# Graph layer sums: 175 of 625 edge groups counted in place of 125, in rings of 18 gathered and 7 counted groups

### What does this kernel compute?

```python
dst = minimum((12500 * uniform(400000) ** 2.0).astype(int32), 99999)   # then sorted, src permuted with it
def sage_conv(x, src, dst, W_l, b_l, W_r, n):
    agg = segment_sum(x[src], dst, n);  cnt = segment_sum(ones, dst, n)
    return (agg / maximum(cnt, 1.0)[:, None]) @ W_l.T + b_l + x @ W_r.T
x = layernorm(x + sage_conv(relu(sage_conv(x, ...)), ...))
# attention: 4 heads of 16
Q, K, V = x @ Wq.T + bq, x @ Wk.T + bk, x @ Wv.T + bv;  Ee = edge_attr @ We.T + be
score = exp(clip((K[src] * Q[dst] * 0.25 * Ee).sum(-1), -5, 5))
out = layernorm(x + segment_sum(V[src] * score, dst, n))
```

### What does the change do?

The counted groups become 175: 125 with one window of ten nodes, as before, and fifty with two windows of ten nodes each, counted one window after the other with the same place one-hots. A ring is 18 gathered and 7 counted groups, nine windows, and a pass has 25 rings as before. The counts of the five single windows and those of the four others are kept and multiplied by the node rows apart (98 blocks each), so this part has twice as many products as before. The gathered rows have six slots in place of five, GpSimd may still start a group once the group four before it has been summed; the gathered groups' one-hots have three buffers in place of four and are made one group ahead in place of two; the sums of three groups are added at a time in place of two; a further block of a group is multiplied behind the next group's sum. The edge attribute tiles stand in successive groups of the ring, where before one group in four had none in the first pass. The sources of the counted groups are loaded for each ring anew. The attention pass is as before.

```diff
-SUM_SLOTS = SLOTS - 1
+SUM_RING = 18
+ONE, TWO = 5, 2
+SUM_SLOTS = 6
+HOTS = 3
+SET = 3
 BEHIND = 2
-FREE = SLOTS - 1
+FREE = SUM_SLOTS - 2
...
-    GC = TURNS
+    COUNTED = ONE + TWO
+    G1, G2 = ONE * BIG, TWO * BIG
+    GC = G1 + G2
     GS = G - GC
-    SUM_RING = SUBS * SUM_SLOTS
-    ROWS = SUBS * W
+    WINDOWS = (ONE, 2 * TWO)
+    ROWS = tuple(n * W for n in WINDOWS)
...
-        ps_main = [bank[:, half * (D + 1):(half + 1) * (D + 1)] for bank in (ps_sum, ps_q) for half in range(2)]
+        ps_main = [bank[:, i * (D + 1):(i + 1) * (D + 1)] for bank in (ps_sum, ps_q) for i in range(SET)]
...
-        ps_rows = ps_kv[0:ROWS, 0:D + 1]
+        ps_rows = (ps_hot32[0:ROWS[0], D + 1:2 * (D + 1)], ps_kv[0:ROWS[1], 0:D + 1])
+        ps_row_sums = ps_hot32[:, 2 * (D + 1):(2 + ONE) * (D + 1)].rearrange("p (s f) -> p s f", s=ONE)
...
-        tiles_at = {}
-        for s in range(SUBS):
-            for k in range(K):
-                tiles_at.setdefault(3 * s + (1 if k < 2 else 2), []).append((s, k))
-        copied_at = {3 * s + 4: s for s in range(SUBS)}
-        beyond_at = {3 * s + SLOTS: s for s in range(SUBS)}
-        first_rows = 3 * SUBS + 1
-        spread = SUM_RING - 1 - first_rows
-        blocks_at = {first_rows + i: (i * NB // spread, (i + 1) * NB // spread) for i in range(spread)}
+        window_list = [(c, 0) for c in range(ONE)] + [(ONE + c, second) for c in range(TWO) for second in range(2)]
+        windows_at = {3 * (w // 2) + 2 * (w % 2): w for w in range(len(window_list))}
+        copied_at = {at + 1: w for at, w in windows_at.items()}
+        beyond_at = {SUM_SLOTS + c: c for c in range(COUNTED)}
+        blocks_at = {9: (0, 0, NB), 14: (1, 0, 33), 15: (1, 33, 66), 16: (1, 66, NB)}
+        row_hots_at, row_sums_at = {12: 0, 15: 1}, {13: 0, 16: 1}
+        assert max(windows_at) + 2 <= 14 and windows_at[6] == ONE - 1 and max(beyond_at) + BEHIND < SUM_RING
+        turned_at = {EE_A: {i: i for i in range(SUBS * EE_A)}, EE_B: {i * 3 // 2: i for i in range(SUBS * EE_B)}}
+        SOURCES = ((0, 10), (10, SUM_RING))
...
+                    if j == 0 and more_sums:
+                        sp.wait_ge(p.number, T * NUMBERS + NUMBERS)
+                        hold(sp)
+                        load_counted(ring)
+                    if j in (2, 4):
+                        part = j // 2 - 1
+                        sp.wait_ge(p.summed, T * SUM_RING + (SOURCES[part][1] + FREE))
+                        hold(sp)
+                        if more_sums:
+                            load_sources(part, ring, 2 * (phase * BIG + rings) + part)
...
+                def gather_group(at, u):
+                    for k in range(K):
+                        row_gather(into[:, u, k, 0:width], src_ids[:, at, k:k + 1], p.got[u])
+                def sum_ring(T, first_slots_free):
+                    for at in range(SUM_RING):
+                        for part, (first, _) in enumerate(SOURCES):
+                            if at == first:
+                                pool.wait_ge(ids_in, T * (16 * 2) + 16 * (phase * BIG * 2 + part + 1))
+                        if not (first_slots_free and at < SUM_SLOTS):
+                            pool.wait_ge(through, T * SUM_RING + at + 1)
+                            hold(pool)
+                        gather_group(at, at % SUM_SLOTS)
+                        if at in beyond_at:
+                            if first_slots_free and at == min(beyond_at):
+                                pool.wait_ge(table_ready, 1)
+                            beyond_windows(T, beyond_at[at])
...
+                def count_window(T, w):
+                    for k in range(K):
+                        pe.wait_ge(p.pair_hot, T * (len(window_list) * K) + (w * K + k + 1))
+                        for half, bank in enumerate(ps_counts):
+                            if k == 0:
+                                pe.wait_ge(p.copied, T * (2 * len(window_list)) + (2 * w + half + 1))
+                            mm = nc.tensor.matmul(bank, place_hot[:, k, :], pair_hot[:, k, half * HALF * W:(half + 1) * HALF * W],
+                                                  start=(k == 0), stop=(k == K - 1))
+                        mm.then_inc(p.counted, 1)
...
+                def sum_first_windows(T, i):
+                    pe.wait_ge(p.row_hot, T * 3 + (i + 1))
+                    for s in range(ONE):
+                        mm = nc.tensor.matmul(ps_row_sums[:, s, 0:width], row_hot[0:ROWS[0], s, :], rows[0:ROWS[0], 0, 0:width], start=True, stop=True)
+                    mm.then_inc(p.row_summed, 1)
...
+                    for chunk in range(0, SUM_RING, SUM_SLOTS):
+                        words = sum_words(ENG.PE, T, chunk - 1, SUM_SLOTS + 1)
                         for u in range(SUM_SLOTS):
-                            at = j * SUM_SLOTS + u
-                            before, first, more = words[u]
-                            g = t * SUM_SLOTS + u
-                            pe.wait_ge(p.got[at % SLOTS], (T * (SUM_RING // SLOTS) + at // SLOTS) * (16 * K) + 16 * K)
-                            pe.wait_ge(p.hot, g + (1 if at % 2 else 2))
+                            at = chunk + u
+                            g = T * SUM_RING + at
+                            pe.wait_ge(p.got[u], T * (SUM_RING // SUM_SLOTS * 16 * K) + (chunk // SUM_SLOTS + 1) * (16 * K))
+                            pe.wait_ge(p.hot, g + 1)
                             hold(pe)
-                            sum_group(ps_main[at % 4], sum_hot[at % 4], at % SLOTS, p.summed)
-                            for s, k in tiles_at.get(at, []):
-                                count_tile(T, s, k)
+                            sum_group(ps_main[at % (2 * SET)], sum_hot[at % HOTS], u, p.summed)
+                            if at in windows_at:
+                                count_window(T, windows_at[at])
                             if at in blocks_at:
                                 count_rows(T, *blocks_at[at])
-                            with pe.If(more):
-                                with pe.Fori(0, more) as i:
-                                    n = before + i
-                                    pe.wait_ge(p.x_added, n + 1)
-                                    pe.wait_ge(p.x_hot, n + 1)
-                                    hold(pe)
-                                    sum_group(ps_further, sum_hot_x, at % SLOTS, p.x_summed)
-                            if at in beyond_at:
-                                sum_beyond(T, beyond_at[at])
-                            e = first_e + t * per + u
-                            if 0 < u <= per:
-                                edge_products(e - 1)
-                            if u < per:
-                                turn_attr(u, e, t * 16 + 16 * (phase * TURNS + 1))
-                    sum_windows(T)
+                            if at in row_sums_at:
+                                sum_first_windows(T, row_sums_at[at])
+                            if at:
+                                sum_further(words[u], (u - 1) % SUM_SLOTS)
+                            if at - 1 in beyond_at:
+                                sum_beyond(T, beyond_at[at - 1])
+                            if at - 1 in turned_at[per]:
+                                edge_products(T * (SUBS * per) + (first_e + turned_at[per][at - 1]))
+                            if at in turned_at[per]:
+                                i = turned_at[per][at]
+                                turn_attr(i % per, T * (SUBS * per) + (first_e + i), T * (SUBS * 16) + 16 * (phase * TURNS + i // per + 1))
+                    sum_further(words[SUM_SLOTS], SUM_SLOTS - 1)
+                    sum_other_windows(T)
...
+            def pair_hots(p, T, w):
+                c, second = window_list[w]
+                for k in range(K):
+                    dve.wait_ge(p.counted, T * (len(window_list) * K) + (w * K + k + 1))
+                    if not second:
+                        v.tensor_scalar(place_hot[:, k, :], sum_columns, place[:, c * K + k:c * K + k + 1], None, ALU.is_equal)
+                    v.tensor_scalar(pair_hot[:, k, :], numbers, pair[:, w * K + k:w * K + k + 1], None, ALU.is_equal).then_inc(p.pair_hot, 1)
...
-                        if at % 2:
+                        if at % SET == 1:
                             dve.wait_ge(p.hot, g + 1)
-                            add_two(p, words[u:u + 2], at - 3, T * (SUM_RING // 2) + at // 2 + 1, nodes, count_edges)
-                        sum_one_hots(g + BEHIND, block_at(words[u + 2 * BEHIND + 1][1]), sum_hot[(at + BEHIND) % 4], p.hot)
-                        for s, k in tiles_at.get(at + 1, []):
-                            pair_hots(p, T, s, k)
-                add_windows(p, T, counted_words(ENG.DVE, T * SUBS, SUBS), words[SUM_SLOTS + 1:SUM_SLOTS + BEHIND + 1], nodes, count_edges)
-            def sum_pairs(p, nodes, count_edges, destinations_follow):
```

(102 more changed lines are left out.)

354 lines of the change are left out of this document (178 added, 176 removed).

### What did one profiled run look like?

How to read it: one execution, slowest core, us unless ns; L and a number is a source line. 1 busy time by engine, 2 the same in 40 slices (tenths; PEclk the granted TensorE clock), 3 DMA queues, 4 the chain that set the end, 5 groups by cost and what they waited for, 6 DMA issues and landing times.

```text
span 10449.2 us, 198992 instructions
## 1 busy us (share of the span) xinstructions
PE 7452.6 (71%) x55262; PEld 6645.9 (64%) x55263; DVE 4978.7 (48%) x11869; ACT 2119.8 (20%) x4676; POOL 7748.8 (74%) x8220
## 2 busy tenths in 40 slices
PE   5777777776776776776777777666666777777776
PEld 4666666666666555655666666566666666777776
DVE  4444444444444443444444445455555555555556
ACT  1111111111111111111111112222333333333333
POOL 6777777777775777777777776777777777777776
PEclk8777778777777777677777777555555555555555
DMA  3223322222222222222222222223333333233332
GB/s 79 67 67 72 68 67 69 66 68 66 66 66 61 55 55 54 54 59 54 55 54 53 57 53 60 79 78 80 79 80 79 79 80 79 78 80 79 78 80 75
DMA packets 861565, 712.24 MB, mean 68 GB/s; under 512 B 474848, under 2 KB 730496, under 8 KB 860496
## 3 DMA queue, kind: packets, MB, share of 16 engines
q0 software_dynamic: 260000, 369.16, 15.7%
q1 hardware_dynamic: 515297, 225.59, 8.9%
q10 hardware_dynamic: 85325, 105.63, 3.0%
HBM read 584.55 MB, written 115.24 MB: 67 GB/s over the span
## 4 chain that ended last, share of the span: by engine, by line
POOL 48%; issue 23%; PE 19%; DMA 4%; DVE 3%; DVEq 1%; POOLq 1%; SPq 0%; ACT 0%; ACTq 0%
POOL kv L587 48%; PE ps_kv L723 5%; PE ps_sum L683 4%; PE ps_q L683 3%; DMA kv<-h_rows,src_ids 2%; PE ps_e L700 2%; PE ps_hot L683 2%; DMA kv<-in_x,src_ids 2%; PE ps_kv L714 1%; PE ps_kv L732 1%; PE ps_t L692 1%; POOLq L404 1%; DVE between L1267 1%; PE ps_e L698 0%; DVE node_h L1233 0%
## 5 line engine op out<-in xcount | busy, mean ns | idle before, releaser
L587 POOL DMA_INDIRECT kv<-kv_rows,src_ids x3125 | 2948.6, 944 | 953.5 <-issue 949.1
L587 POOL DMA_INDIRECT kv<-h_rows,src_ids x2500 | 2361.5, 945 | 834.1 <-issue 799.6
L587 POOL DMA_INDIRECT kv<-in_x,src_ids x2500 | 2359.8, 944 | 824.0 <-issue 779.1
L683 PE MATMUL ps_sum<-kv,hot 128*128 128x65 f32 x5000 | 961.0, 362 | 814.8 <-DMA kv<-h_rows,src_ids 332.4
L683 PEld LDWEIGHTS ps_sum<-kv,hot 128*128 128x128 f32 x5000 | 914.5, 277 | 894.2 <-issue 893.7
L885 PE MATMUL ps_sum<-message,node_h 128*128 128x64 f32 x6260 | 1471.9, 422 | 0.2
L885 PEld LDWEIGHTS ps_sum<-message,node_h 128*128 128x128 f32 x6260 | 1399.6, 331 | 12.2 <-DVE message L1480 0.8
L683 PE MATMUL ps_q<-kv,message 128*128 128x65 f32 x5000 | 752.1, 306 | 350.1 <-DMA kv<-h_rows,src_ids 203.2
L714 PE MATMUL ps_kv<-between,hot 128*128 128x490 bf16 x2500 | 835.5, 479 | 216.6 <-DVE between L1267 203.6
L683 PEld LDWEIGHTS ps_q<-kv,message 128*128 128x128 f32 x5000 | 725.1, 226 | 394.9 <-issue 394.4
L1267 DVE TENSOR_SCALAR between<-ps_t,message 128x980 bf16<-128x980 f16 x1250 | 899.0, 719 | 0.0
(11 more groups left out here) (242 smaller groups left out, 10606.6 us busy)
## 6 DMA issues: line engine op xcount, KB each, us to landing
node_q<-in_edge_attr SPq DMA_DIRECT2D x125, 480.0 KB
edge_space<-ee_rows SPq DMA_DIRECT2D x125, 480.0 KB
kv<-kv_rows,src_ids POOLq DMA_INDIRECT x3125
kv<-in_x,src_ids POOLq DMA_INDIRECT x2500
node_q<-in_edge_attr SPq DMA_DIRECT2D x125, 320.0 KB
kv<-h_rows,src_ids POOLq DMA_INDIRECT x2500
edge_space<-ee_rows SPq DMA_DIRECT2D x125, 320.0 KB
ee_rows<-node_q ACTq DMA_DIRECT2D x25, 1440.0 KB
```

Of the source, the lines that this page charges most:

```text
L587: nc.gpsimd.indirect_dma_start(out=into_slot, out_offset=None, in_=table_rows, in_offset=bass.IndirectOffsetOnAxis(ap=ids, axis=0),).then_ ...
L683: mm = nc.tensor.matmul(to[:, 0:D + 1], one_hots[:, k, :], sum_rows[:, u, k, :], start=(k == 0), stop=(k == K - 1))
```

### How long did it take before?

| | of the kernel before |
|---|---|
| profiled execution, own time | 10450.98 us |
| span of its profile | 10449.2 us |
| GpSimd busy | 7748.8 us (74%), 8125 gathers |
| TensorE busy (multiplying) | 7452.6 us (71%) |
| VectorE busy | 4978.7 us (48%) |
| ScalarE busy | 2119.8 us (20%) |
| mean granted TensorE clock | 0.649 |
| products of further blocks, L683 into `ps_hot` | x1880, ten to a group |
| shares of the chain that ended last | GpSimd 48%, issue 23%, TensorE 19%, DMA 4%, VectorE 3% |

### Did it help?

New time over old: 1.0269, so slower.

The changed kernel takes 10726.0 us (median of 8 runs, 10711.8 to 10733.7) against 10444.4 us before on the same chip: a ratio of 1.0269, with a 95% interval of 1.0258 to 1.0280. It is slower by 282 us, where 535 us less were forecast.

A forecast was written before the change was run, and what follows sets the result against it. GpSimd's gathers were taken to bound the kernel; rings of 117 and 115.5 us, from 127.4 and 126.5, save 25 x 10.4 + 25 x 11 = 535 us, attention unchanged, giving 9910 us, range 9820 to 10060.

The forecast's parts named there:

- What bounds the kernel before: In both summing passes GpSimd's gathers bound a ring at 127.4 and 126.5 us; 90 gathers make a floor of 113 us.
- TensorE's work: In a new ring TensorE needs 94 us at full clock, against some 73 before, and fits under 113 us.
- I allow 4 us of stalls a ring in the first pass and 2.5 us in the second: Stalls added to the 113 us floor in each summing pass, with ten edge tiles: rings of 117 and 115.5 us.
- The way named for the other side: TensorE falls behind, waits keep it at 1.2 GHz, rings take some 135 us, ending about 10830 us; chance of slower 0.05.

### Why was the prediction wrong?

**The main cause.** The changed kernel is slower because each further block (a group's second block of 128 nodes) is a round trip between TensorE and VectorE that the shorter and fuller ring no longer hides. Leaving the 180 blocks out of the changed kernel brought it from 10726.0 to 9786.0 us, 940 us less; leaving 188 out of the kernel before brought 46 us. The blocks' products alone, without the handing over, cost 44 us, so the round trips account for some 896 us, VectorE's own work for the blocks included. The sum closes: with the blocks left out of both kernels the changed one is 608 us faster, the blocks cost it 940 - 46 = 894 us more than they cost the kernel before, and 894 - 608 = 286 us is the slowdown, measured as 282 us.

**What stays open.** The kernel before had round trips too: TensorE idled 404.2 us in front of these products there, 384.5 us in the changed kernel. No run separates what the new order of work added to a round trip from what the old one would have cost in a ring without slack. Of the new order two things are measured: making the block's one-hot before the pair one-hots (one-hots of source block and node, for the counted groups) gave back 208 us, and the stop behind the products, new with the change, kept TensorE idle for at least 140.5 us.

**What bounds the kernel before: right.** The prediction said that GpSimd's gathers bound a ring at 127 and 126.5 us and that 90 of them make a floor of 113 us. Without further blocks the rings of the changed kernel took 112.0 to 112.7 us.

**TensorE's work: right.** The forecast was 94 us a ring at full clock, about 5 us of it for further blocks, against a floor of 113 us. Without further blocks TensorE was busy 90.4 us in a ring of the first pass, at a mean clock of 0.9. The added count tiles and node-row products fit; they are not what made the kernel slow by themselves.

**The step that failed: "I allow 4 us of stalls a ring in the first pass and 2.5 us in the second".** GpSimd waited 20.5 us a ring for TensorE (1025.7 us over 50 rings), some 24 us in the first pass and 17 us in the second. The prediction counted further blocks as products alone, about 5 us a ring. It did not follow their hand-overs: the change put a block's products behind the next group's sum and window, its one-hot behind as many as five pair one-hots of 0.83 us (before, two or three), and a wait for the addition behind the products. The block looked at held TensorE for 9.5 us (5.1 us for the one-hot, 2.4 us of products, 2.0 us for the addition). Making the one-hot one group earlier gave back 208 us with no work removed.

**The second miss: the turn of the ring.** It was left out of the sum. At a ring's end VectorE adds 13 windows, each behind the one before, then prepares the next ring; TensorE waited about 12.5 us there in the first pass, against some 6 us before the change. With 6 of these additions left out the kernel took 10542.5 us, 184 us less, all of their length. But the turn costs this only together with the further blocks: without them TensorE waited still longer there, about 13.5 us, and the rings stayed at 112 us. The 184 us are therefore not a cost beside the 940 us.

**Where it shows.** In the first pass rings with two further blocks took 122 us in the mean, rings with five 140 us, where 117 us were forecast for all. In both passes most of the first rings, light in further blocks, were faster than before and the late ones slower, and the late ones outweigh them.

**The way named for the other side: right in part.** It had TensorE fall behind while it waits for one-hots, its clock kept at 1.2 GHz, with rings of 135 us and an end at 10830 us; the rings took 133 us and 128 us in the mean, and the end was 10726 us. The clock was not kept down: ring by ring the mean was 0.76 to 0.93. Its chance of 5% was too low: nothing read beforehand ruled the coupling out, for GpSimd's short waits before the change show only that the lead was enough for the old order of work. Attribute loads had no part: no wait for one stands among TensorE's.

**The clock.** TensorE's mean granted clock rose, from 0.649 to 0.701, so a lower clock is not what sets the changed kernel apart. But around one further block the stretches of the changed kernel show this:

```profile
core 0: us, PE busy (x) PEld busy (x) DVE busy (x) ACT busy (x) POOL busy (x), PEclk, DMA share, GB/s
2013.00:2023.30 10.30, 10.15 (x72) 7.60 (x70) 7.02 (x19) 3.78 (x10) 7.76 (x9) 1.00 0.31 75
2028.40:2032.80 4.40, 2.37 (x10) 2.20 (x11) 0.55 (x3) 0.00 (x0) 3.45 (x4) 0.50 0.15 30
```

Busy for 10.15 of 10.30 us TensorE had 2.4 GHz; after 5.08 us of waiting it had 1.2 GHz, and the ten instructions took 2.37 us in place of 1.23. The Trainium skill ("TensorE: Matmul & The Clock Gate", part 1) states that an idle TensorE falls to 1.2 GHz and activity brings 2.4 GHz back; the trace agrees. The work behind the block ran slowly too: an edge tile and the next group's products took 0.50, 1.49, 0.85 and 2.00 us, where the same four had taken 0.32, 0.83, 0.49 and 1.23 us before the wait. So the wait cost its length and, by these lengths, an estimated 3 us of slower work. How much of the 896 us is this, no run separates.

**The shared bank.** The wait for the addition came with the new home of the row sums, in the bank of `ps_further`, the accumulator of further blocks. The Trainium skill ("PSUM — Partial Sum Buffer", section "PSUM bank collisions raise a hardware error") states that two engines must not use one bank of the same partitions at once; no run here shows such a collision, since all of them order the accesses, nor what the kernel would take with `ps_further` in a bank of its own.

### What carries over to other kernels?

When a change shortens the work of the bounding engine, follow each hand-over between the other engines through the new order (who waits, what stands ahead of the awaited instruction in the producer's queue, what the consumer holds up meanwhile) and price it by the whole round trip, not by the work handed over. Free time on TensorE and VectorE (busy for 90 and 69 us in a ring of 113 us) says nothing of two engines that take turns. A wait that costs nothing under a long ring, as these did before the change, can cost its full length under a shorter one. Where the data makes some rounds heavier than others, compare light and heavy rounds in one trace, and all of them, since single rounds scatter: that pointed to the cause here before any experiment.

### What did the runs show of the hardware?

A chain of small dependent additions on VectorE costs 0.64 us each from start to start in the first pass: some 0.35 us for its two instructions of 0.15 and 0.22 us, which overlap a little, and 0.29 us of idle time behind the one before. The gathers kept their pace in the kernels before and after the change and in the one without further blocks: 0.94 us busy and about 0.30 us of issue each.
